# The order of the row maxima in an attention loop: 384 and 256 columns first, 128 eighth, the combination of the halves one step later

**Profiler page.** The page is one execution under the profiler, slowest core; times in us unless marked ns, Lnnn a source line. Parts: engine busy times, 40 slices in busy tenths (PEclk is TensorE's granted clock), DMA queues, the critical chain, the costliest instruction groups (busy, mean ns, idle before and its releaser), DMA issues. The chain is left out here.

```text
span 1950.2 us, 34355 instructions
## 1 busy us (share of the span) xinstructions
PE 1663.4 (85%) x11952; PEld 1122.0 (58%) x11952; DVE 1059.8 (54%) x1584; ACT 961.9 (49%) x1537; POOL 1052.4 (54%) x797
## 2 busy tenths in 40 slices
PE   4747994599999999999999999999999985929992
PEld 4536773365565565566566555655655555717771
DVE  5544664755555555555554555565455554616663
ACT  4536873454444444444444544444454444707881
POOL 1672664076556655655665665565566540763663
PEclk9988997599999999999999999999999995969996
DMA  7484772340000010010001001000100100324765
GB/s 225 134 252 152 226 239 78 96 151 28 38 32 27 24 46 24 27 46 24 27 24 46 24 27 46 24 27 24 46 25 26 46 24 22 110 85 165 221 210 138
DMA packets 107826, 158.64 MB, mean 81 GB/s; under 512 B 20453, under 2 KB 83306, under 8 KB 100097
## 3 DMA queue, kind: packets, MB, share of 16 engines
q1 hardware_dynamic: 97792, 141.08, 22.4%
q0 software_dynamic: 9984, 16.96, 2.6%
HBM read 82.59 MB, written 44.38 MB: 65 GB/s over the span
## 5 line engine op out<-in xcount | busy, mean ns | idle before, releaser
L1047 POOL TENSOR_TENSOR pacc<-pacc,Pr 128x768 f32<-128x768 f32 (+3 forms) x320 | 548.4, 1714 | 254.4 <-ACT Pr L1277 239.1
L1277 ACT ACTIVATE Pr<-sc 128x1024 f32<-128x1024 f32 (+3 forms) x386 | 309.0, 810 | 324.9 <-PE sc L1477 324.6
L1073 DVE TENSOR_REDUCE halves<-wide 128x2 f32<-128x1024 f32 (+3 forms) x260 | 266.2, 1024 | 200.9 <-PE wide L1449 137.3
L1490 PE MATMUL zp<-Pr,Vs 128*64 128x512 f32 (+3 forms) x1536 | 290.1, 499 | 0.0
L442 POOL DMA_INDIRECT expert_rows<-yall,ring x184 | 185.3, 1007 | 175.1 <-DVE yall L600 131.8
L571 DVE TENSOR_TENSOR act_l<-act_f,act_h 128x512 fp32r<-128x512 f32 x248 | 171.4, 691 | 156.1 <-ACT act_f L693 156.1
L43 POOL TENSOR_TENSOR pacc<-Pr,ones_g 128x1024 f32<-128x1024 f32 x64 | 121.2, 1893 | 229.8 <-ACT Pr L1277 229.8
L1444 PE MATMUL wide<-KH,QH 64*128 64x512 f32 (+3 forms) x780 | 166.8, 424 | 51.4 <-DVE halves L1073 45.7
L436 POOL DMA_INDIRECT sorted_rows<-rows,slot_i x128 | 131.5, 1027 | 125.1 <-DVE expert_i L559 86.8
L1490 PEld LDWEIGHTS zp<-Pr,Vs 128*64 128x64 f32 x1536 | 93.2, 136 | 142.9 <-issue 127.0
L1444 PEld LDWEIGHTS wide<-KH,QH 64*128 64x128 f32 x780 | 73.4, 185 | 172.7 <-DVE halves L1073 105.3
(11 more groups left out here) (206 smaller groups left out, 3538.3 us busy)
## 6 DMA issues: line engine op xcount, KB each, us to landing
wslot<-split_weights SPq DMA_DIRECT2D x47, 1026.5 KB, 5.4
xbh<-xh_g SPq DMA_DIRECT2D x33, 512.0 KB, 3.0
xbl<-xl_g SPq DMA_DIRECT2D x33, 512.0 KB, 3.6
ring<-sorted_rows SPq DMA_DIRECT2D x46, 260.0 KB, 5.7
split_weights<-wslot SPq DMA_DIRECT2D x9, 1024.0 KB, 7.1
sorted_rows<-ring SPq DMA_DIRECT2D x4, 1495.0 KB, 11.3
sorted_rows<-empty SPq DMA_DIRECT2D x1, 5980.0 KB, 19.4
yall<-in_L_ffn_W SPq DMA_DIRECT2D x16, 256.0 KB, 7.5
```

Source lines behind the costliest of these rows:

```text
L1047: nc.gpsimd.tensor_tensor(old, old, new, ALU.add).then_inc(padd_ready, 1)
L1073: nc.vector.tensor_reduce(out, wide[:, :, 0:w], AX_X, ALU.max, negate=True).then_inc(wide_free, 1)
L1277: nc.scalar.activation(Pr[s % NPR][:, :, 0:w], sc[s % 2][:, :, 0:w], ACT.Exp, scale=SCALE).then_inc(p_ready, 1)
L1490: last = mm(zp[h, q0 - CH * k:CH], Vs[slot][:, kt, a * C:(a + 1) * C], Pr[s % NPR][:, a, 0:w], start=first, stop=end)
```

**Old kernel.**

| | before |
|---|---|
| median of 3 runs | 1950.47 us |
| the profiled execution | 1951.96 us |
| its span in the trace | 1950.2 us |
| TensorE busy, whole span | 1663.4 us (85%) |
| VectorE, ScalarE, GpSimd busy | 1059.8, 961.9, 1052.4 us |
| TensorE busy from 400 to 1600 us, per 200 us | 190.0 to 190.8 us, granted clock 1.00 |
| first maximum of two units, 11 units apart | 817.33 and 1232.63 us, so 37.75 us a unit |
| VectorE's reduction for 128, 256, 384, 512 columns (x 2 heads) | 0.42, 0.69, 0.96, 1.22 us |
| TensorE from the start of a maximum to that of the step behind it: 128, 256, 384 columns with mask; 512 without; 512 with | 0.27, 0.32, 0.38; 0.34; 0.44 us |

**Reference program.**

```python
q = jnp.einsum('bsd,dhk->bshk', resid, W_Q)
k = jnp.einsum('bsd,dhk->bshk', resid, W_K)
v = jnp.einsum('bsd,dhk->bshk', resid, W_V)
scores = jnp.einsum('bqhc,bshc->bhqs', q, k) / jnp.sqrt(64)
scores = jnp.where(causal_mask, MASK_FILL, scores)      # causal_mask: key after query
probs = jax.nn.softmax(scores, axis=-1)
z = jnp.einsum('bhqs,bshc->bqhc', probs, v)
out = jnp.einsum('bqhc,chd->bqd', z, W_out) + b_out
...
x = x + 0.5 * _L0_ffn_ref(_layernorm(x, axis=-1), ...)
x = x + _L0_attn_ref(_layernorm(x, axis=-1), ...)
x = x + 0.5 * _L0_ffn_ref(_layernorm(x, axis=-1), ...)
```

**Modification.** The tiles of the maxima are taken in another order. Before, the first eight had 512, 128 (masked), 512, 512, 256 (masked), 512, 512 (masked) and 384 (masked) columns. After, they have 384 (masked), 256 (masked), 512, 512, 512, 512, 512 (masked) and 128 (masked). The last four stay as they were (512, 384, 128, 256, all masked). In the loop the two halves are combined behind the ninth reduction instead of the eighth; ahead of the loop that stays behind the eighth.

```diff
         tiles = [(t, half, min(CH, P * (t + 1) - CH * half)) for t in (*range(QT, ST), *range(QT))
                  for half in range(1 if t < QT else 2)]
-        maxes = [tiles[i] for i in (0, 1, 2, 4, 3, 6, 7, 5, 11, 10, 8, 9)]
+        maxes = [tiles[i] for i in (5, 3, 0, 2, 4, 6, 7, 1, 11, 10, 8, 9)]
         NM1 = 2 * QT
         NMAX = len(maxes)
...
                     dve.wait_ge(wide_ready, wide_count(u, i))
                     nc.vector.tensor_reduce(out, wide[:, :, 0:w], AX_X, ALU.max, negate=True).then_inc(wide_free, 1)
-                if i == NM1 - 1:
+
+
+                if i == (NM1 if u is not None else NM1 - 1):
 
                     if u is None:
                         dve.wait_ge(odd_free, NM1 // 2)
                     else:
-                        dve.wait_ge(wide_free, wide_count(u, i))
+                        dve.wait_ge(wide_free, wide_count(u, NM1 - 1))
                     nc.vector.tensor_tensor(NM[1][:, :, 0:P:C], halves[:, 0], halves[:, 1], ALU.min).then_inc(nm_ready, 1)
```

**Forecast.** TensorE was taken to bound the loop, busy for 95% of it; +0.04 + 0.31 - 0.58 = -0.23 us a unit, times 32 about -7.4 us, gave 1943 us, range 1939 to 1948.

**After the run.** New time over old: 0.9975, so close to no change.

The changed kernel takes 1947.20 us (median of 9 runs, 1944.14 to 1948.91), and the kernel before 1951.71 us (median of 9, 1949.36 to 1953.41). The ratio is 0.9975, with a 95% interval of 0.9966 to 0.9984: faster, by 3.1 to 6.6 us.

A forecast was written before the change was run, and what follows sets the result against it.

The forecast's parts named there:

- the main term: Eighth maximum: 128 columns for 384 cut the reduction to 0.42 us, the stretch to the ninth from 1.63 to 1.05: -0.58 us.
- the gain at the first tile: First maximum: 384 columns for 512 bring the second 1.62 us behind instead of 1.83, -0.21 us, which isn't kept.
- The fourth maximum starts 0.04 us later: Fourth maximum: ScalarE's step moves back with the scores, so it starts later than before, +0.04 us a unit.
- The fifth tile: Fifth maximum: 512 columns for 256 make the sixth wait 0.29 us and come 1.83 us behind instead of 1.52: +0.31 us.
- combining the two halves one step later: Combination leaves the gap ahead of the ninth reduction for one behind it, where TensorE projects values over 3 us: nothing.
- The feared way: Behind the ninth maximum ScalarE or GpSimd take its gain back, the 0.35 us loss stays: 1961 us; slower had chance 0.03.

**Why the prediction was right, and where its sum was off.**

The forecast was faster, 1943 us with a range of 1939 to 1948, from a sum of -0.23 us in each of 32 units. Measured were 1947.20 us, faster, and -0.11 us a unit. The direction and the mechanism of the main term were right, but the sum gave twice the real gain of the loop, because one small term was too small and another was missing.

That the time still fell into the range is in part luck. The forecast started from 1950.47 us, and the kernel before, measured with the changed one, took 1951.71. From there the loop's 3.6 us lead to 1948.1 us, just outside; a further 0.9 us, which the loop doesn't show, brought the median to 1947.20.

- The main cause of the outcome, as forecast: the eighth tile has 128 columns instead of 384. VectorE's reduction there takes 0.42 us instead of 0.96, and the wait of 0.47 us of TensorE for the shared PSUM tile ahead of the ninth maximum is gone. From the eighth to the ninth it takes 0.98 us instead of 1.63, -0.65 us a unit. The forecast was -0.58, with 1.05 us for TensorE's own work; 0.98 shows that this work is shorter than that. It may not even be what ends last: the ninth maximum starts 0.06 us behind the end of VectorE's reduction (830.50 and 830.56), nearly as the fourth does, for which the trace shows a wait (0.05 us, 819.76 and 819.81), and its weights are loaded no earlier. So VectorE probably still sets this stretch; no run took a tile that would decide it. With only the second and eighth tile of before exchanged (the combination behind the ninth reduction), the kernel took 1943.07 us against 1952.41 (ratio 0.9945, 0.9929 to 0.9962), so this place alone gives more than the whole change. With 384 columns back in the eighth place and 128 in the first, it took 1966.96 us (ratio 1.0072): without the eighth place the change would be a loss.
- The forecast that the gain at the first tile is not kept: right. The first to second maximum shrank by 0.20 us, and the third to fourth grew by 0.25. VectorE has to do a step of the reciprocal between the second and the third reduction, and ScalarE delivers the input of that step behind its exponentials, at a time that the first score matmuls set and not the reductions.
- The size of that term: wrong. "The fourth maximum starts 0.04 us later" was 0.12 (5.05 us behind the first for 4.92). The forecast counted only the later start of the score matmuls behind the masked first tile (0.38 us behind it for 0.34). But the first of these pairs of matmuls also took longer behind the short mask matmuls: the second pair starts 0.70 us behind the tile (814.76 to 815.46), and before it was 0.57 (817.34 to 817.91). ScalarE's exponentials start 1.60 us behind the tile for 1.47, and VectorE's step of the reciprocal 3.18 us for 3.04. Before:

```profile
817.34 0.50 PE L1444 MATMUL wide<-KH,QH 64*128 64x512 f32 x2
817.67 0.40 PE L1462 MATMUL sc<-QH,KH 64*128 64x512 f32 x2
817.91 0.39 PE L1464 MATMUL sc<-QH,KL 64*128 64x512 f32 x2
...
818.81 1.02 ACT L1277 ACTIVATE Pr<-sc 128x1024 f32<-128x1024 f32 x1 [0.75 <-PE sc L1477]
```

After:

```profile
815.14 0.48 PE L1464 MATMUL sc<-QH,KH 64*128 64x512 f32 x2
815.46 0.39 PE L1466 MATMUL sc<-QH,KL 64*128 64x512 f32 x2
...
816.36 1.02 ACT L1279 ACTIVATE Pr<-sc 128x1024 f32<-128x1024 f32 x1 [0.88 <-PE sc L1479]
```

- The fifth tile, 512 columns for 256: forecast +0.31 us for the wait ahead of the sixth, measured +0.30 (1.82 us for 1.52).
- What the prediction left out: the stretch behind that wait is longer too, 4.16 us for 4.06. The sum ended at the start of the sixth maximum. In the kernel before, the weights of the sixth (a row of PEld) were loaded at 825.38, 0.23 us ahead of its matmul:

```profile
825.38 0.19 PEld L1444 LDWEIGHTS wide<-KH,QH 64*128 64x128 f32 x2
825.61 0.39 PE L1444 MATMUL wide<-KH,QH 64*128 64x512 f32 x2
825.93 0.66 PE L1426 MATMUL one<-ident_r,NM 128*128 128x128 f32 x4
```

After the change the load is held by the same semaphore as the matmul, and both start when it is released:

```profile
823.46 0.19 PEld L1446 LDWEIGHTS wide<-KH,QH 64*128 64x128 f32 x2 [0.52 <-DVE halves L1073]
...
823.46 0.51 PE L1446 MATMUL wide<-KH,QH 64*128 64x512 f32 x2 [0.20 <-DVE halves L1073]
823.89 0.66 PE L1428 MATMUL one<-ident_r,NM 128*128 128x128 f32 x4
```

The next matmul comes 0.43 us behind the maximum instead of 0.32. With 256 columns put back into the fifth place and 512 into the second, the fifth to seventh took 5.58 us instead of 5.98: both parts, 0.30 and 0.10, went away together. That the late load is the cause of the second part is read from the rows: in all six kernels the sixth to seventh took 4.06 us where the load came ahead (three kernels) and 4.16 where it didn't (three). The Trainium skill, page "TensorE: Matmul & The Clock Gate", section "Architectural detail: the array is 16× 32×32, not 1× 128×128", says that TensorE's queue can pull a weight load ahead of matmuls that are still running. The block of the kernel before agrees, with a load 0.23 us ahead of its matmul; the block of the changed kernel shows a load that came no earlier than its matmul.
- The forecast that combining the two halves one step later brings nothing: right. With the combination put back behind the eighth reduction, and the new order kept, the kernel took 1947.72 us (ratio 0.9976, 0.9967 to 0.9986), the same as the changed kernel.
- The feared way, that ScalarE or GpSimd take the gain back behind the ninth maximum, did not happen: from there to the next unit it is 21.87 us for 21.86.

The terms as measured are +0.12 (first to fourth), +0.30, +0.11 and -0.65, which is about -0.11 us a unit and 3.6 us in all. Against the forecast, +0.08 was missing in the first of them, the +0.11 was missing whole, and the -0.65 was forecast 0.07 too small. The measured medians are 4.5 us apart, inside the interval of 3.1 to 6.6.

**What to carry to other kernels.**

Where two engines hand one buffer back and forth, compare at every hand-over what the producer has to do in between with what the consumer takes, and put the short pieces where the producer has the least to do: here 128 columns in front of a wait of 0.47 us gave 0.65 us, while short tiles ahead of an instruction that waits for a third engine gave nothing. A wait can cost more than its idle time, as with the sixth maximum here, where the stretch behind it grew by 0.11 us as well; and idle time can be hidden by the way the ends of rows are drawn. So measure from the start of one hand-over to the next over a whole cycle, and not by the total of the waits, which fell by 0.56 us a unit here while the unit fell by 0.11. When a change exchanges several pieces, try the one exchange that pays, alone: it was worth -0.25 us a unit against -0.11 for the whole.

**What the runs showed of the hardware that was not expected.**

A pair of 512-column matmuls (two heads) whose weights are loaded only as it starts has a row of 0.50 us in the trace; where the load came about 0.2 us ahead, as at the third and the sixth maximum of the kernel before, the row is 0.40 us. After the change both have 0.50. An estimate from this is 2 x 0.10 us in each of 32 units, or 6.4 us, of the 6.6 us by which TensorE's busy time grew. So its busy share rose, from 95.2% to 96.4% of the stretch from 600 to 1400 us (761.49 and 771.12 of 800 us), with the same instructions. The Trainium skill, page "Perfetto Trace Analysis", section "Tensor Engine Instruction (MATMUL, LD_WEIGHTS)", says that the end of a matmul in a profile is estimated and not observed; these traces don't show how far the ends are off, but busy time grew here while the same instructions took less time in all, so starts are the safer reading.

The combination of the halves, 8 numbers a partition, took 1.39 us in the kernel before and takes 0.21 us after. VectorE and GpSimd in the kernel before:

```profile
832.68 1.89 POOL L43 TENSOR_TENSOR pacc<-Pr,ones_g 128x1024 f32<-128x1024 f32 x1 [2.95 <-ACT Pr L1277]
...
833.22 1.39 DVE L1080 TENSOR_TENSOR NM<-halves 128x8 fp32r<-128x8 f32 x1
```

and in the changed kernel:

```profile
830.65 1.90 POOL L43 TENSOR_TENSOR pacc<-Pr,ones_g 128x1024 f32<-128x1024 f32 x1 [3.36 <-ACT Pr L1279]
...
832.36 0.21 DVE L1082 TENSOR_TENSOR NM<-halves 128x8 fp32r<-128x8 f32 x1
```

In both it ends as GpSimd's instruction does (834.61 and 834.57 us; 832.57 and 832.55 us). With the combination back behind the eighth reduction and the new order kept, it started 0.12 us ahead of GpSimd's instruction (832.80 and 832.92) and took 0.17 us. With 384 columns back in the eighth place and 128 in the first, it started in the middle of a shorter instruction of GpSimd and took 0.37 us, again up to that one's end. These times are the same within 0.06 us in all 32 units of each of these kernels. The Trainium skill, page "SBUF — State Buffer", section "SBUF: two separate sides", says that a VectorE instruction with two inputs in SBUF and a GpSimd instruction that reads SBUF exclude one another: the one that starts first holds the other off for its whole length. These cases agree with it where GpSimd started first; the 0.17 us of the other case are too short to show GpSimd held off. VectorE's busy time fell by about 1.2 us a unit through this (437.93 to 413.39 us between 600 and 1400 us), and the time of the kernel not at all: TensorE's next hand-over is nearly 4 us behind the ninth maximum (833.24 to 837.15 before), and from the ninth maximum to the next unit it takes 21.86 us before and 21.87 after.
